# Fused causal attention and spectral layer on 8 cores: SyncE's order of the first rows' transfers, rotary sums through PSUM, order of the tail

**Profile.** The page is one execution under the profiler, slowest core; times in us unless marked ns, Lnnn a source line. Parts: engine busy times, 40 slices in busy tenths (PEclk is TensorE's granted clock), DMA queues, the critical chain, the costliest instruction groups (busy, mean ns, idle before and its releaser), DMA issues.

```text
span 102.6 us, 3047 instructions; the slowest of 8 cores (95.4 to 102.6 us)
## 1 busy us (share of the span) xinstructions
PE 91.0 (89%) x1294; PEld 47.4 (46%) x1294; DVE 66.5 (65%) x133; ACT 60.9 (59%) x114; POOL 16.3 (16%) x37
## 2 busy tenths in 40 slices
PE   5866999999998749999999999998799999999760
PEld 2215222465844114654464643454356556657340
DVE  4975699889899933646859999999970200033641
ACT  5065755776320024764463388978899899993620
POOL 7940064063030520000003000300011000000000
PEclk9999999999999995555599999999999999999999
DMA  0799964952532321132000000000000000000002
GB/s 19 195 264 320 237 108 143 252 163 66 159 108 84 125 70 40 36 114 91 0 0 0 11 0 6 0 11 0 0 6 0 11 6 0 6 0 0 0 18 84
DMA packets 7210, 7.06 MB, mean 69 GB/s; under 512 B 1362, under 2 KB 5650, under 8 KB 7198
## 3 DMA queue, kind: packets, MB, share of 16 engines
q1 hardware_dynamic: 7198, 6.88, 23.9%
HBM read 4.80 MB, written 2.03 MB: 67 GB/s over the span
## 4 chain that ended last, share of the span: by engine, by line
PE 56%; DMA 15%; ACT 10%; SPq 8%; DVE 6%; issue 2%; DVEq 0%; ACTq 0%
PE ps L739 18%; PE ps L712 13%; PE ps L676 7%; ACT pr L961 5%; DMA q_scr<-qparts 4%; DMA xk<-in_x_keys 4%; DMA k_scr<-kparts 3%; DMA q<-rows_out 3%; SPq L439 3%; SPq L433 3%; PE ps L720 3%; PE ps L786 2%; PE ps L564 2%; PE ps L686 2%; PE ps L748 2%
## 5 line engine op out<-in xcount | busy, mean ns | idle before, releaser
L1098 DVE TENSOR_REDUCE negm<-ps 128x2 f32<-128x1024 f32 (+7 forms) x60 | 44.1, 793 | 10.3 <-PE ps L686 5.7
L961 ACT ACTIVATE pr<-ps 128x512 f32<-128x512 f32 (+1 forms) x58 | 37.7, 708 | 17.8 <-PE ps L720 17.1
L676 PE MATMUL ps<-kb,q 64*64 64x512 bf16 (+7 forms) x192 | 23.3, 365 | 0.0
L712 PE MATMUL ps<-q,kb 51*64 51x512 bf16 (+15 forms) x256 | 19.6, 316 | 3.3 <-DMA q<-rows_out 2.1
L739 PE MATMUL ps<-pr,vpad 128*32 128x256 f32 (+3 forms) x384 | 21.5, 342 | 0.2 <-ACT oraw L951 0.2
L712 PEld LDWEIGHTS ps<-q,kb 51*64 51x64 bf16 (+1 forms) x256 | 8.1, 114 | 11.9 <-issue 5.3
L739 PEld LDWEIGHTS ps<-pr,vpad 128*32 128x32 f32 x384 | 9.3, 111 | 6.8 <-issue 3.0
L676 PEld LDWEIGHTS ps<-kb,q 64*64 64x64 bf16 (+1 forms) x192 | 8.4, 113 | 6.4 <-issue 3.3
L720 PE MATMUL ps<-mq,mk 64*64 64x128 bf16 (+1 forms) x144 | 11.1, 224 | 0.0
L1111 DVE RECIPROCAL rden<-ps 128x16 f32<-128x16 f32 (+1 forms) x5 | 1.2, 238 | 14.7 <-PE ps L748 12.5
L686 PE MATMUL ps<-mk,mq 64*64 64x128 bf16 x128 | 10.7, 234 | 0.0
(11 more groups left out here) (92 smaller groups left out, 91.5 us busy)
## 6 DMA issues: line engine op xcount, KB each, us to landing
kb<-k_scr SPq DMA_DIRECT2D x12, 96.0 KB
rope<-in_rope SPq DMA_DIRECT2D x2, 512.0 KB, 7.1
k_scr<-kparts SPq DMA_DIRECT2D x2, 288.0 KB, 4.5
q<-q_scr SPq DMA_DIRECT2D x6, 96.0 KB
xk<-in_x_keys SPq DMA_DIRECT2D x2, 256.0 KB, 3.8
late<-in_late SPq DMA_DIRECT2D x1, 384.0 KB, 4.4
k_scr<-kparts SPq DMA_DIRECT2D x2, 192.0 KB, 3.0
q_scr<-qparts SPq DMA_DIRECT2D x1, 288.0 KB, 3.2
```

The source lines that it names most:

```text
L676: mm = pe.matmul(ps[j * QB:(j + 1) * QB, b, at % BANK:at % BANK + n], q[HALF_AT[r], 2 * g + j, x * QB:(x + 1) * QB], kb[HALF_AT[r], c // H ...
L712: mm = pe.matmul(ps[keys, bank, col:col + (TILES - kt) * QB], kb[at, kt // HT, 2 * g + j, k0:k0 + QB], q[at, 2 * g + j, kt * QB:], start=( ...
L961: act.activation(pr[:, at:at + len(banks), :], ps[:, bank:bank + len(banks), :], ACT.Exp, scale=SCALE).then_inc(s_read, len(banks))
L1098: ins = dve.tensor_reduce(most, scores, AX_X, ALU.max, negate=True)
```

**Starting point.**

| | us |
|---|---|
| time, three runs | 106.86, 106.61, 104.13 (median 106.61) |
| profiled execution: its time | 104.35 |
| profiled execution: span of the slowest core | 102.6 |
| cores 1 and 7: span, mean granted PE clock | 102.6, 0.933 and 102.3, 0.923 |
| the other six cores: span, mean granted PE clock | 95.4 to 96.9, 0.990 to 0.998 |
| busy on core 1: PE, DVE, ACT | 91.0, 66.5, 60.9 |

**Reference program.**

```python
# x: (4, 1024, 128), H = 16 heads of 8
x = x + attn(layernorm(x))     # qkv with bias, rotary on q and k, causal softmax, out_w, out_b
x = x + ffn(layernorm(x))      # real(ifft(fft(x) @ (w_real + 1j*w_imag))) + bias
```

**Modification.** On SyncE the first group's row transfers (`rows_to_q(0, 0)`) are issued ahead of `load_q(2)` and `load_k(2, 0)`, which follow them; `load_k(2, 1)` moves behind the second `rows_to_q`. In both rotary sums the first product is written back into its own PSUM bank and read from there by the sum, with the second product in SBUF; the waits of PE for these banks are moved from "read" to "rotated". PE issues `project_k(1, 1)` two selections earlier, ScalarE copies the second queries' rows out ahead of the first parts of the second key half, and in the tail PE turns the first half of the attention ahead of the first residual matmuls.

```diff
--- before.py
+++ after.py
@@ -464,13 +464,13 @@
             load_k(1, 0)
             sp.wait_ge(k_out[1], PARTS * 16)
             load_k(1, 1)
-            load_q(2)
-            load_k(2, 0)
             for g, n in SETS:
                 rows_to_q(g, n)
                 if (g, n) == (0, 0):
+                    load_q(2)
+                    load_k(2, 0)
+                if (g, n) == (0, 1):
                     load_k(2, 1)
-                if (g, n) == (0, 1):
                     load_q(3)
                     load_k(3, 0)
                     load_k(3, 1)
@@ -616,12 +616,12 @@
             select_k(0, 0)
             project_k(1, 0)
             select_k(0, 1)
-            pe.wait_ge(q_read, 2)
+            pe.wait_ge(q_rotated, 2)
             select_q(0, 0)
             select_k(0, 2)
+            project_k(1, 1)
             select_q(0, 1)
             select_q(0, 2)
-            project_k(1, 1)
             for a in range(PARTS):
                 select_q(1, a)
 
@@ -787,7 +787,7 @@
                 elif what == "max":
                     if g == 0:
                         if n == 1:
-                            pe.wait_ge(k_read, 4)
+                            pe.wait_ge(k_rotated, 4)
                         if n == LATER_QUERIES_FROM:
                             pe.wait_ge(q_selected, 4)
                         if n == FULL_FROM:
@@ -842,8 +842,8 @@
                                    start=False, stop=True, skip_group_check=True)
                 mm.then_inc(out_projected, 1)
 
+            turn_attention(0)
             residual(0)
-            turn_attention(0)
             turn_last(1)
             residual(1)
             keep_warm(LAST_WARM[0], PV_BANK)
@@ -926,9 +926,9 @@
                 act.copy(qparts[:, 1, c], qrest[:, c]).then_inc(q_part1, 1)
             k_rows_out(0)
             q_rows_out(0)
+            q_rows_out(1)
             for n in range(len(PIECES)):
                 first_part(1, n)
-            q_rows_out(1)
             for n in range(len(PIECES)):
                 second_part(1, n)
             values_out(0)
@@ -1048,20 +1048,23 @@
                 ins = dve.tensor_scalar(xn[:, t, :], xk[:, t, :], mv[:, t, 0:1], rstd[:, t:t + 1], ALU.subtract, ALU.mult)
             ins.then_inc(xn1_done, 1)
 
+
             def rotary_k(half):
 
                 for j in range(2):
                     dve.wait_ge(k_projected, 2 * half + j + 1)
-                    dve.scalar_tensor_tensor(out=kprod[:, half, j], in0=ps[:, K_BANK[half][j], :],
+                    turned = ps[:, K_BANK[half][j], :]
+                    dve.scalar_tensor_tensor(out=kprod[:, half, 1] if j else turned, in0=turned,
                                              scalar=bq[:, 2 + j:3 + j], in1=rope[:, j, half * HALF:(half + 1) * HALF],
                                              op0=ALU.add, op1=ALU.mult).then_inc(k_read, 1)
                 dve.wait_ge(k_read, 2 * half + 2)
                 for c in PIECES:
-                    dve.tensor_tensor(kprod[:, half, 0, c], kprod[:, half, 0, c], kprod[:, half, 1, c], ALU.add).then_inc(k_rotated, 1)
+                    dve.tensor_tensor(kprod[:, half, 0, c], ps[:, K_BANK[half][0], c], kprod[:, half, 1, c], ALU.add).then_inc(k_rotated, 1)
 
             def rotary_q(j):
                 dve.wait_ge(q_projected, j + 1)
-                return dve.scalar_tensor_tensor(out=qprod[:, j].rearrange("p (t c) -> p t c", t=TILES),
+                out = qprod[:, 1] if j else ps[:, Q_BANK[0], :]
+                return dve.scalar_tensor_tensor(out=out.rearrange("p (t c) -> p t c", t=TILES),
                                                 in0=ps[:, Q_BANK[j], :].rearrange("p (t c) -> p t c", t=TILES),
                                                 scalar=bq[:, j:j + 1], in1=own_columns(rope[:, j]),
                                                 op0=ALU.add, op1=ALU.mult).then_inc(q_read, 1)
@@ -1074,7 +1077,7 @@
             rotary_q(1)
             dve.wait_ge(q_read, 2)
             for c in PIECES:
-                dve.tensor_tensor(qprod[:, 0, c], qprod[:, 0, c], qprod[:, 1, c], ALU.add).then_inc(q_rotated, 1)
+                dve.tensor_tensor(qprod[:, 0, c], ps[:, Q_BANK[0], c], qprod[:, 1, c], ALU.add).then_inc(q_rotated, 1)
             for n, c in enumerate(PIECES):
                 dve.wait_ge(q_part0, n + 1)
                 dve.tensor_tensor(qrest[:, c], qprod[:, 0, c], qparts[:, 0, c], ALU.subtract).then_inc(q_rested, 1)
```

**Predicted.** SyncE's queue was taken to bound the stretch around the change. With no clock falling, the slowest core gives 96.9 - 1.3 - 0.4 = 95.2 us of span, plus 1.75 between span and time: 97.0 us, range 94.8 to 100.8.

**After the run.** The edit saved 8.2% of the run time.

The changed kernel took 95.97 us (median of four, 95.67 to 98.12) against 105.62 us (104.13 to 106.86) measured beside it: a ratio of 0.9185, 95% interval 0.9105 to 0.9265. The ratio compares fast executions alone, those in which neither die lags at a lower clock and the time is within 1.5% of the fastest, and so it is not the 0.909 of the two medians. Its profiled execution took 96.18 us.

What follows compares the result with a forecast made beforehand.

Steps and rivals of the forecast that it cites:

- a clock that no longer falls: Cores 1 and 7, clock halved from 37.7 us for about 14 us after PE's wait: the larger part of the gain.
- the wait itself: PE's wait for the first maxima rows behind group 2's loads: 2.1 us on core 1, 1.3 us on core 0, would go.
- The sums: Rotary sums of the queries, one operand in PSUM: up to 0.8 us back ahead of the q store, about half reaching the end.
- The tail: Row of PE matmuls without a wait at the end, where two items trade places: 0.
- The strongest way to the other side: Halved clock comes from another PE gap and meets more cores earlier: about 108 us; slower by over 2% given 0.04.
- PE's new waits for the rotated sums: Named beside the wait for reloaded keys near 33.9 us as a possible other gap behind the halved clock; no own size.
- none would fall without the wait: No core's clock expected to fall once PE's wait for the rows goes, since cores with 1.3 us idle kept theirs.

**Why the prediction was right, and what it left out.**

**The main cause is a clock that no longer falls.** In the kernel before, SyncE issued four loads for a later stage ahead of a small transfer of row maxima that PE was about to need. PE stood idle for it, 1.1 to 2.3 us, and on cores 1 and 7 its granted clock then went from 1.00 to 0.50 for about 14 us. The time is that of the slowest core, so these two set it: they ended at 102.6 and 102.3 us, the last of the other six at 96.9, which makes 5.7 us. With PE kept busy through the wait by eight matmuls on zeros, the order of the issues as before, the kernel took 98.61 us against 105.88: 7.3 us by the medians, 5.7 us for the quickest execution of the kernel before (104.20) against the profiled one of the filled kernel (98.50). The medians are further apart because other executions of the kernel before lost more cores, up to five of eight, and some of them for longer (mean clocks down to 0.90, spans up to 105.2 us). With only the new order of issues the kernel took 96.61 us, and with only the old order put back into the changed kernel 105.66 us instead of 95.97. The Trainium skill, in "TensorE: Matmul & The Clock Gate", section "What's actually happening", says that the throttled state is the default and activity releases it; the run with PE kept busy agrees, with a mean clock of at least 0.989 on all eight cores of its profile.

**The second part is the wait itself.** The prediction took the slowest core that had kept its clock, core 4 with 96.9 us, and subtracted 1.3 us for the wait, the figure of core 0. Core 4 had waited 1.42 us, and with only the new order of issues its stretch from the first sum of the queries to the end shrank from 80.6 to 79.0 us, by 1.67 us: a term 0.4 us too small. The six cores that had kept their clock gained 0.6 to 2.3 us this way, the least on core 0, where a wait for reloaded keys came in its place. The kernel with only the new order took 2.0 us less than the one with the wait filled, but that is the length of the eight matmuls (1.9 us) and no measure of the wait.

**The sum of the forecast** came out at 95.2 us of span and the slowest core of the changed kernel ended at 94.4. From core 4 to core 4, the order of the issues took away 1.67 us where 1.3 were put, and the sums and the order of PE's and ScalarE's items 0.71 us where 0.4 were put, 0.7 us together. That the two ends compare at all is luck: core 4 owed its 96.9 us in part to a late first sum, at 16.28 us, 0.86 us or more after the others, and in the changed kernel core 7 happened to begin almost as late, at 16.17 us, which is the last 0.1 us, while core 4 began at 14.96 and ended at 93.2 us. The other 0.2 us of the 1.0 us between 97.0 and 95.97 is that the median of four is quicker than the profiled execution, 96.18.

**The sums: right in size, wrong in route.** The prediction gave the sums of the queries up to 0.8 us and let half reach the end, because they lie ahead of the store of the queries' parts. They went from 1.62 to 0.76 us, and with both operands back in SBUF the changed kernel took 96.43 us against 95.97: 0.46 us, from two separate measurements (0.4 us by the lengths on core 1). But the gain doesn't go by the store. In the changed kernel SyncE had issued group 1's loads at 28.5 us on core 0 and had nothing to issue until the rows were ready at 30.5. The gain goes over PE and DVE: rotated queries, their parts, selection, scores, maxima. With the old order of issues put back into the changed kernel, group 1's loads were issued only 0.3 us sooner on core 3 for sums that were 0.86 us faster, PE waited up to 2.5 us, and the time was 105.66 us: while the rows stand behind the loads, the faster sums don't show in the time, which is that of a core with a halved clock. The two cores that kept their clock did gain, 79.3 and 79.4 us from the first sum to the end against 80.3 to 81.5 us before. What slowed the sums is the same in every trace: with two SBUF operands, beside a GpSimd operation that reads SBUF, 0.80 to 0.89 us each, with one of them in PSUM 0.41 to 0.43 us (starts overlap, so two take 0.76 us), and GpSimd's two operations went from 1.49 to 1.30 us. The Trainium skill, in "SBUF — State Buffer", section "SBUF: two separate sides", says that VectorE with two SBUF inputs and GpSimd lock each other out of a port pair that they share; these traces agree, and show both engines paying.

**What the prediction left out.** PE's earlier projection of the keys, and ScalarE's copy of the second queries ahead of the first key parts, got no price. They give 0.21 us up to the first rows, and 0.2 us of the time (96.61 against 96.43 us with the old sums in both; the spreads, 96.54 to 96.88 and 96.14 to 96.75, overlap).

**The tail is worth 0,** as forecast. From PE's first turn of the last values to the last addition it was 8.76 us on core 0 before (83.95 to 92.71) and is 8.77 us now (81.75 to 90.52). ScalarE has the attention sooner, and PE uses it at the same place in its row of work.

**The strongest way to the other side did not happen,** though its gap exists: with the new order alone, core 0 waited 0.76 us for the reloaded keys at 34 us and kept its clock. PE's new waits for the rotated sums have no price of their own: they stand in the changed kernel both with the new sums and with the old ones, and no core lost its clock in either.

**What stays open** is why some cores fell in the kernel before and others didn't. The prediction reasoned that cores with 1.3 us of idle time had kept their clock; so had core 3 with 2.3 us, while core 7 lost it after 1.6 us. These are the first scores with the rows on core 3 and on core 7:

```profile
37.51 0.40 PE L712 MATMUL ps<-q,kb 64*64 64x512 bf16 x2 [2.26 <-DMA q<-rows_out]
...
37.09 0.40 PE L712 MATMUL ps<-q,kb 64*64 64x512 bf16 x2 [1.63 <-DMA q<-rows_out]
```

The wait's length alone doesn't decide, and in seven executions of the same kernel it was each time another set of two to five cores, every core at least once. The forecast that none would fall without the wait held, 0 of 64 cores in the executions of the changed kernel and of the kernel before with only the new order of issues; a safe length of idle time doesn't follow from these runs.

**What to carry to other kernels.**

Read the span and the granted clock of each core first: where one core ends 6 us behind its equals, look for PE's idle time just before its clock fell, and fill it with idle work before rearranging anything, since that one run parts the clock from the wait. The filling has a length of its own, 1.9 us here on every core, which is not the price of the wait. Take the view of the cores of several executions, as which core falls changes from one to the next. A queue that issues in program order should issue what the engines need next ahead of bulk loads for a later stage, even if the next transfer is 3 KB and isn't ready yet.

**What the runs showed of the hardware.**

Not expected were:

- Gaps of PE of 1.4 to 2.5 us, between stretches in which it is busy, were followed by a halved clock on six cores of six in one profile; gaps of 1.1 to 2.3 us were on two of eight cores in another, and cores with 1.1, 1.2, 1.3, 1.4, 1.8 and 2.3 us kept theirs.
- Which cores fall is different in every execution: 26 of 56 cores in seven executions of the kernel before, never fewer than two of eight.
- The halved clock lasted about 14 us though PE was busy all the time, and cost a core about 6 us: from the first sum to the end it was 87.4 us on core 1 (wait 2.1 us) against 81.5 us on core 3 (wait 2.3 us, clock kept), and 86.9 us on core 7 (1.6 us) against 81.0 us on core 5 (1.8 us, kept).
- An addition of 128x256 fp32 on VectorE took 0.80 to 0.89 us with both inputs in SBUF beside GpSimd, and 0.41 to 0.43 us when GpSimd was not reading or when one input was in PSUM.
- In the kernel before SyncE took 0.70 to 0.81 us to issue each of the loads and of the rows' transfers, 3 KB as much as 96 KB.
